# Moving the values' scale and projections of two attentions within a five-stage decoder kernel

## The edit

The maximum of the values moves on VectorE from behind the low-rank normalisation to the last step of the feed-forward; its scale follows the layer norm instead of the key evacuations. TensorE's transposes of the maxima and the spreading of the scales move ahead of the query and key projections, and the self-attention's value projections are interleaved with the transposes of CN, two tiles behind, in banks 6 and 7 of PSUM. ScalarE's evacuations follow. `keep_warm` moves up, takes a bank, multiplies a constant, and is called in four more places: at the last steps of the feed-forward (5 products each) and around the transposes of the maxima (4 and 6). In the self-attention's loop of 16 units, the weight scaling goes to unit 2 and the query padding to unit 13, and the first step of the cross-attention no longer waits for the last unit; the second does.

```diff
@@ -690,17 +690,19 @@

             for s in range(NT):
                 copy_T(2, s, s)
-            for s in range(NT):
-                act.wait_ge(S["cnT_psum"], s + 1)
-                a.activation(CNT[:, s * P:(s + 1) * P], ps[:, s % 2, 0:P], ACT.Identity, scale=lng[:, 0:1], bias=lnb[:, 0:1]).then_inc(S["cnT_ready"], 1)
+            act.wait_ge(S["vstat_psum"], 2)
+            a.activation(svrow[:, :, :], ps[:, 7, :].rearrange("p (a c) -> p a c", a=4), ACT.Copy).then_inc(S["vrow_ready"], 1)
+            for s in range(NT + 2):
+                if s < NT:
+                    act.wait_ge(S["cnT_psum"], s + 1)
+                    a.activation(CNT[:, s * P:(s + 1) * P], ps[:, s % 2, 0:P], ACT.Identity, scale=lng[:, 0:1], bias=lnb[:, 0:1]).then_inc(S["cnT_ready"], 1)
+                if s >= 2:
+                    t = s - 2
+                    act.wait_ge(S["v4_psum"], t + 1)
+                    a.activation(V4[:, t, :, 0:HD], ps[:, 6 + t % 2, 0:D].rearrange("p (h c) -> p h c", h=H), ACT.Copy).then_inc(S["v4_ready"], 1)
             for j in range(8):
                 act.wait_ge(S["upq_psum"], j + 1)
                 a.activation(QT4[:, j % 4, (j // 4) * 512:(j // 4 + 1) * 512], ps[:, 2 + 2 * (j % 3), :], ACT.Copy).then_inc(S["upq_ready"], 1)
-            act.wait_ge(S["vstat_psum"], 2)
-            a.activation(svrow[:, :, :], ps[:, 1, :].rearrange("p (a c) -> p a c", a=4), ACT.Copy).then_inc(S["vrow_ready"], 1)
-            for t in range(NT):
-                act.wait_ge(S["v4_psum"], t + 1)
-                a.activation(V4[:, t, :, 0:HD], ps[:, 2 + t % 2, 0:D].rearrange("p (h c) -> p h c", h=H), ACT.Copy).then_inc(S["v4_ready"], 1)

             def route_exp(lo, hi, count):

...
@@ -793,6 +795,11 @@
             T = nc.tensor
             pe.wait_ge(S["const_ready"], 17)

+            def keep_warm(bank, count):
+
+                for _ in range(count):
+                    T.matmul(ps[:, bank, :], identb[:, :], identb[:, :].unsqueeze(1).to_broadcast([P, 4, P]), start=True, stop=True)
+
             def to_T(m, s, src, ready, count):

                 c = m * NT + s + 1
@@ -875,6 +882,8 @@
                     last.then_inc(S["h3_psum"], 1)
                 if s >= 2:
                     u = s - 2
+                    if s >= NT - 2:
+                        keep_warm((s + 1) % 2, 5)
                     pe.wait_ge(S["qh_ready"], u + 1)
                     if u >= 1:
                         pe.wait_ge(S["qhT_ready"], u)
@@ -888,44 +897,48 @@
                         last = T.matmul(ps[:, 7, 0:D], QHT[:, u % 2, k, :], w2t[:, k, :], start=(k == 0), stop=(k == KF - 1))
                     last.then_inc(S["out3_psum"], 1)

+            keep_warm(0, 4)
+            pe.wait_ge(S["vmax_ready"], 1)
+            for k in range(KD):
+                last = T.transpose(ps[:, 6, k * P:(k + 1) * P], vmax[:, k * P:(k + 1) * P], identf[:, :])
+            last.then_inc(S["vstat_psum"], 1)
+            keep_warm(0, 6)
             pe.wait_ge(S["low_loaded"], 16 * 9)
             for s in range(NT + 1):
                 if s < NT:
                     to_T(2, s, XN[:, s, :], S["xn_ready"], 3 * NT + s + 1)
                 if s >= 1:
                     project(2, s - 1, s - 1, 2 + (s - 1) % 4, wdown2, 2 * LOW, S["low_psum"], S["cn_ready"], 2 * (s - 4))
-            for s in range(NT):
-                pe.wait_ge(S["cn_ready"], 2 * (s + 1))
+            pe.wait_ge(S["vscale_ready"], 4)
+            for a in range(2):
+                for k in range(KD):
+                    last = T.matmul(ps[:, 7, (a * KD + k) * P:(a * KD + k + 1) * P], svb[:, a * KD + k, :], identf[:, :], start=True, stop=True)
+            last.then_inc(S["vstat_psum"], 1)
+            for s in range(NT + 2):
+                if s < NT:
+                    pe.wait_ge(S["cn_ready"], 2 * (s + 1))
+                    if s >= 2:
+                        pe.wait_ge(S["cnT_ready"], s - 1)
+                    T.transpose(ps[:, s % 2, 0:P], CN[:, s, :], identf[:, :]).then_inc(S["cnT_psum"], 1)
                 if s >= 2:
-                    pe.wait_ge(S["cnT_ready"], s - 1)
-                T.transpose(ps[:, s % 2, 0:P], CN[:, s, :], identf[:, :]).then_inc(S["cnT_psum"], 1)
-            pe.wait_ge(S["cnT_ready"], NT)
+                    t = s - 2
+                    pe.wait_ge(S["cnT_ready"], t + 1)
+                    if t >= 2:
+                        pe.wait_ge(S["v4_ready"], t - 1)
+                    elif t == 1:
+                        pe.wait_ge(S["vrow_ready"], 1)
+                    T.matmul(ps[:, 6 + t % 2, 0:D], CNT[LOW:P, t * P:(t + 1) * P], wuv[LOW:P, :], start=True, stop=True).then_inc(S["v4_psum"], 1)
             for j in range(8):
                 half, g = j // 4, j % 4
                 cols = slice(half * 512, (half + 1) * 512)
                 if j >= 3:
                     pe.wait_ge(S["upq_ready"], j - 2)
                     pe.wait_ge(S["upk_ready"], j - 2)
+                if j == 2:
+                    pe.wait_ge(S["v4_ready"], NT)
                 bank = 2 + 2 * (j % 3)
                 T.matmul(ps[:, bank, :], wupq[0:LOW, g, :, :].rearrange("p r c -> p (r c)"), CNT[0:LOW, cols], start=True, stop=True).then_inc(S["upq_psum"], 1)
                 T.matmul(ps[:, bank + 1, :], wupk[LOW:P, g, :, :].rearrange("p r c -> p (r c)"), CNT[LOW:P, cols], start=True, stop=True).then_inc(S["upk_psum"], 1)
-
-            pe.wait_ge(S["vmax_ready"], 1)
-            for k in range(KD):
-                last = T.transpose(ps[:, 0, k * P:(k + 1) * P], vmax[:, k * P:(k + 1) * P], identf[:, :])
-            last.then_inc(S["vstat_psum"], 1)
-            pe.wait_ge(S["vscale_ready"], 4)
-            for a in range(2):
-                for k in range(KD):
-                    last = T.matmul(ps[:, 1, (a * KD + k) * P:(a * KD + k + 1) * P], svb[:, a * KD + k, :], identf[:, :], start=True, stop=True)
-            last.then_inc(S["vstat_psum"], 1)
-            for t in range(NT):
-                if t == 0:
-                    pe.wait_ge(S["upq_ready"], 7)
-                    pe.wait_ge(S["upk_ready"], 7)
-                if t >= 2:
-                    pe.wait_ge(S["v4_ready"], t - 1)
-                T.matmul(ps[:, 2 + t % 2, 0:D], CNT[LOW:P, t * P:(t + 1) * P], wuv[LOW:P, :], start=True, stop=True).then_inc(S["v4_psum"], 1)

             def heads4(buf, g, b, lo, hi):

...
@@ -1044,6 +1050,9 @@
                     h, q = n % H, n // H
                     if h == 0:
                         pe.wait_ge(S["q5pad_ready"], 2 * max(q + 1, 2))
+                    if n == 1:
+                        pe.wait_ge(S["oq4_ready"], G4)
+                        pe.wait_ge(S["uq5_ready"], 2)
                     if n >= 3:
                         pe.wait_ge(S["exp5_ready"], n - 2)
                     for c in range(2):
...
@@ -1338,6 +1347,8 @@
                     v.tensor_scalar(QH[:, s % 2, :], g3, -ROUND, None, ALU.add).then_inc(S["qh_step"], 1)
                     dve.wait_ge(S["qh_step"], 2 * s + 2)
                     dve.sem_inc(S["qh_ready"], 1)
+                if s == NT:
+                    v.tensor_reduce(vmax[:, :], KV[:, :, D:2 * D].rearrange("p t c -> p c t"), AX.X, ALU.max, apply_absolute_value=True).then_inc(S["vmax_ready"], 1)
                 if s >= 1:
                     u = s - 1
                     dve.wait_ge(S["out3_psum"], u + 1)
@@ -1348,6 +1359,16 @@
             norm_stats(3, NT, 2 * NT)

             norm(3)
+
+            dve.wait_ge(S["vstat_psum"], 1)
+            v.tensor_reduce(vm2[:, :], ps[:, 6, 0:D].rearrange("p (k c) -> p k c", k=KD), AX.X, ALU.max).then_inc(S["vscale_ready"], 1)
+            dve.wait_ge(S["vscale_ready"], 1)
+            v.tensor_scalar(svrv[:, 0, :], vm2[:, :], 1.0 / 127, 1e-8, ALU.mult, ALU.max).then_inc(S["vscale_ready"], 1)
+            dve.wait_ge(S["vscale_ready"], 2)
+            v.reciprocal(svrv[:, 1, :], svrv[:, 0, :]).then_inc(S["vscale_ready"], 1)
+            dve.wait_ge(S["vscale_ready"], 3)
+            v.tensor_copy(svb[:, :, :], svrv[:, :, :].rearrange("p a k -> p (a k)").unsqueeze(2).to_broadcast([P, 4, P])).then_inc(S["vscale_ready"], 1)
+

             for s in range(NT + 1):
                 if s < NT:
@@ -1363,21 +1384,11 @@
                         c = 2 * (s - 1) + k
                         v.tensor_scalar(CN[:, s - 1, k * LOW:(k + 1) * LOW], ps[:, 2 + (s - 1) % 4, k * LOW:(k + 1) * LOW], mv4[:, c, 0:1], rs4[:, c:c + 1],
                                         ALU.subtract, ALU.mult).then_inc(S["cn_ready"], 1)
-            v.tensor_reduce(vmax[:, :], KV[:, :, D:2 * D].rearrange("p t c -> p c t"), AX.X, ALU.max, apply_absolute_value=True).then_inc(S["vmax_ready"], 1)
             v.tensor_reduce(kone[:, :], identf[:, :].rearrange("p (r c) -> p c r", r=4)[:, HD:HD + 4, :], AX.X, ALU.add).then_inc(S["const6_ready"], 1)
             dve.wait_ge(S["const6_ready"], 5)
             for j in range(8):
                 dve.wait_ge(S["upk_psum"], j + 1)
```

(45 more changed lines are left out.)

## The program it belongs to

```python
x = x + _L0_ffn_ref(_layernorm(x), w1, w2)              # feed-forward, quantized activations

cq = _layernorm(x @ W_dq);  ckv = _layernorm(x @ W_dkv)   # x: layer norm of x; 64 wide each
Q = cq @ W_uq;  K, V = split(ckv @ W_ukv)                 # second self-attention, 16 heads of 16
scores = einsum('bhqd,bhkd->bhqk', q, k) / 4, causal
x = x + (softmax(scores) @ v) @ W_o.T

kv = cond @ Wkv + bkv                                     # cross-attention, 1,024 keys for every query
s = max(max(abs(v), axis=keys) / 127, 1e-8)               # one scale for each value column
v = clip(round(v / s), -127, 127) * s
x = x + (quantized_softmax(q @ k.T) @ v) @ Wp + bp

x = x + _L1_ffn_ref(_layernorm(x), ...)                   # 32 routed experts
```

## Baseline

| what | before |
|---|---|
| time, median of 3 runs (lowest to highest) | 616.46 us (614.73 to 626.12) |
| the profiled execution: its own time | 617.81 us |
| the profiled execution: its span | 616.1 us |
| mean granted TensorE clock, share of full speed | 0.888 |
| TensorE matmul / weight load busy | 448.3 us / 292.4 us |
| VectorE busy | 466.4 us (76%) |
| ScalarE busy | 300.4 us (49%) |
| GpSimd busy | 273.2 us (44%) |

### One profiled run, no edit

The page is one execution under the profiler, slowest core; times in us unless marked ns, Lnnn a source line. Parts: engine busy times, 40 slices in busy tenths (PEclk is TensorE's granted clock), DMA queues, the critical chain, the costliest instruction groups (busy, mean ns, idle before and its releaser), DMA issues.

```text
span 616.1 us, 10585 instructions
## 1 busy us (share of the span) xinstructions
PE 448.3 (73%) x3712; PEld 292.4 (47%) x3712; DVE 466.4 (76%) x972; ACT 300.4 (49%) x549; POOL 273.2 (44%) x347
## 2 busy tenths in 40 slices
PE   2967662657888778578887788877777768988781
PEld 1525441335446555334444454544345426767671
DVE  6698999897828975989989989899999762422145
ACT  1451421453430065378877878688896104443330
POOL 6441819997345064402334142334201136888850
PEclk9997795895768999989879988799989798999996
DMA  8750000003300000169989998999999369995545
GB/s 296 211 188 1 0 1 1 1 1 76 61 1 1 1 2 3 36 117 175 179 146 188 172 178 156 162 170 181 177 183 169 120 201 301 259 228 106 89 74 188
DMA packets 186100, 73.89 MB, mean 120 GB/s; under 512 B 159104, under 2 KB 183616, under 8 KB 186048
## 3 DMA queue, kind: packets, MB, share of 16 engines
q1 hardware_dynamic: 181056, 65.35, 50.5%
q0 software_dynamic: 4992, 7.87, 6.8%
HBM read 27.56 MB, written 7.88 MB: 58 GB/s over the span
## 4 chain that ended last, share of the span: by engine, by line
DVE 50%; PE 21%; issue 10%; DMA 9%; POOL 5%; ACT 3%; SPq 1%; DVEq 0%; POOLq 0%; ACTq 0%
DVE nm L1566 20%; DMA sums<-A,slot_token 5%; DVE AT L1388 4%; PE ps L811 4%; DMA A<-in 2%; POOL A L609 2%; PE ps L973 2%; PE ps L1050 2%; PE ps L910 2%; POOL sums L619 2%; DVE b L1572 1%; PE ps L830 1%; PE ps L985 1%; DVE AT L1260 1%; DVE A L346 1%
## 5 line engine op out<-in xcount | busy, mean ns | idle before, releaser
L757 ACT ACTIVATE A<-ps,b,sq 128x1024 int16<-128x1024 f32 x128 | 154.0, 1203 | 41.0 <-DVE b L1572 36.2
L1566 DVE TENSOR_REDUCE nm<-ps 128x1 f32<-128x1024 f32 x128 | 154.9, 1210 | 9.7 <-PE ps L1050 9.6
L1050 PE MATMUL ps<-big,ctx_sb 128*128 128x512 bf16 x256 | 84.1, 413 | 45.5 <-ACT A L757 39.9
L1060 PEld LDWEIGHTS ps<-VI,A 128*128 128x128 f16 x1024 | 44.9, 98 | 41.4 <-DMA A<-A 11.9
L1636 DVE TENSOR_TENSOR AT<-AT,ps 128x128 f32<-128x128 f32 x32 | 9.1, 286 | 59.6 <-ACT AT L773 59.4
L1050 PEld LDWEIGHTS ps<-big,ctx_sb 128*128 128x128 bf16 x256 | 19.5, 102 | 71.8 <-ACT A L757 51.8
L1060 PE MATMUL ps<-VI,A 128*128 128x16 f16 x1024 | 45.4, 171 | 5.8 <-DMA A<-A 5.8
L609 POOL DMA_INDIRECT A<-x_rows,slot_token x32 | 34.9, 1089 | 22.6 <-DVE big L1560 13.1
L619 POOL DMA_INDIRECT sums<-A,slot_token x24 | 38.8, 1616 | 11.3 <-issue 5.8
L547 POOL TENSOR_SCALAR veps<-mv 128x1 f32<-128x1 f32 (+1 forms) x15 | 3.5, 231 | 80.3 <-DVE mv L1402 80.3
L718 ACT ACTIVATE A<-ps 128x768 f32<-128x768 f32 x22 | 16.6, 808 | 43.2 <-PE ps L987 43.2
(11 more groups left out here) (298 smaller groups left out, 1074.3 us busy)
## 6 DMA issues: line engine op xcount, KB each, us to landing
A<-in SPq DMA_DIRECT2D x32, 256.0 KB, 3.6
A<-in SPq DMA_DIRECT2D x32, 128.0 KB, 4.2
A<-in SPq DMA_DIRECT2D x2, 1024.0 KB, 14.1
sums<-zeros SPq DMA_DIRECT2D x4, 512.0 KB, 5.3
A<-A SPq DMA_TRANSPOSE x128, 3.3
A<-sums SPq DMA_DIRECT2D x8, 256.0 KB, 4.8
X<-in SPq DMA_DIRECT2D x1, 1024.0 KB, 6.0
big<-in SPq DMA_DIRECT2D x1, 1024.0 KB, 8.6
```

The source lines that it names most:

```text
L757: a.activation(Y5[:, n % YB, :], ps[:, 2 * (n % 3):2 * (n % 3) + 2, :], ACT.Exp, scale=sq5[:, q, h:h + 1], bias=b5[:, n % 4:n % 4 + 1], ac ...
L1050: done = T.matmul(ps[:, 2 * (n % 3) + c, :], QT5[:, q % 2, h // 2, h % 2, :], KT5[:, h // 2, c * 512:(c + 1) * 512], start=True, stop=True)
L1060: done = T.matmul(ps[:, 6 + q % 2, h * HD:(h + 1) * HD], PT5h[:, m % YB, k, :], VI[:, k, h * HD:(h + 1) * HD], start=(k == 0), stop=(k == 7))
L1566: v.tensor_reduce(nm5[:, n % 4:n % 4 + 1], ps[:, 2 * (n % 3):2 * (n % 3) + 2, :].rearrange("p a c -> p (a c)"), AX.X, ALU.max, negate=True ...
```

## Forecast, written ahead of the run

The prediction took the kernel for a relay with no engine saturated, each step waiting for the last. 10.7 - 3.5 + 2.5 = about 9.7 us before the scores, plus about 2 us at the hand-over, gave 604.7 us, range 600.5 to 609.5.

## Measured

Faster: a run takes 1.1% less time than it did.

| what | before | changed |
|---|---|---|
| time, median of 17 runs each (lowest to highest) | 616.46 us (611.11 to 626.12) | 608.21 us (604.80 to 613.31) |
| ratio to before, 95% interval | | 0.9888 [0.9860, 0.9915] |
| the profiled execution: its own time / span | 617.81 / 616.1 us | 605.82 / 604.1 us |
| mean granted TensorE clock | 0.888 | 0.929 |

The kernel is 1.1% faster: 6.9 us of 616.5, by the interval 5.2 to 8.6 us. Three of the 17 executions of the kernel before (622.8 to 626.1 us) were slow ones, and the ratio leaves them out; that is why the two medians are 8.3 us apart and the ratio gives 6.9.

A forecast was written before the change was run, and what follows sets the result against it.

The forecast's parts named there:

- within 2%: Outcome for the whole kernel's time: a change of no more than 2% either way, given a chance of 0.52.
- 10.7 us lie between the last key evacuation and the scores: Before the self-attention's scores: taking out the values' scale work and eight projections is worth at most 10.7 us.
- The first six value projections hide behind VectorE's normalisation, the last two add about 2 us: Ahead of the query and key projections: six interleaved value projections cost nothing, the last two about 2 us.
- strongest way to the other side: Half clock through interleaved work, TensorE the bound, about 0.9 us more per tile, feed-forward's end 2 us later: about 614 us.
- Maximum and scale stick out by 1.5 us, the fillers cost little: Feed-forward's end and layer norm: maximum costs about 0.5 us, scale operations about 1 us; fillers cost TensorE little.
- Denser work may keep the clock up, 2.5 us with the first scores: First projections: up to 3 us saved by a kept-up clock, counted at half, and about 1 us in first scores.
- The hand-over gives about 2 us: Into the cross-attention: scaling (0.57 us) vanishes in a wait, first scores overlap the last units; about 2 us gained.
- The later stages keep their own pace: After the changed stretches: pace unchanged, so some 11.7 us of gain should reach the end.

## Afterwards

### Why the prediction was right in direction and too large in size

The prediction was 604.7 us with a range of 600.5 to 609.5 us; the median measured is 608.2 us, and the ratio, set on the 616.46 us that the forecast started from, gives 609.6 us, at the slow edge of the range. It put the odds highest on "within 2%", and the time moved by 1.1%, faster and clear of noise. It counted 11.7 us of gain; the changed stretches show 8.7 us in one profiled execution of each kernel, and 6.9 us (5.2 to 8.6) reached the time.

**Main cause of the measured gain.** The scale work of the cross-attention's values (transposing their maxima, turning these into scales, spreading the scales into rows) stood between the key projections and the self-attention's scores, and left that path. From the last residual of the feed-forward to the first score product the kernel took 37.25 us before and 31.04 us after. With the value projections put back behind the keys, so that only the scale work, the maximum and the fillers remained moved, it took 31.15 us; with all of the change but the fillers, 31.15 us as well. So moving the scale work gives the 6 us. About 3 us of them are the scale work itself (2.95 us between the last key evacuation and the first value projection), and 2.5 us are the eight value projections, which took 7.12 us at half clock behind the wait for the scales and 4.6 us with the scales moved and the projections at their old place.

Two smaller parts add to it. From first score product to last maximum 31.07 us became 29.37 us: in the first 5 us of this stretch the granted clock was 0.54 before and 1.00 after. And the hand-over to the cross-attention, from the rounding of its queries to its first maximum, takes 10.25 us in place of 11.90 us in every trace with the new order, with the rest of the change or without it.

This is shown in the stretches: from the feed-forward's second residual to the last score maximum it takes 95.1 and 95.3 us in the two kernels with the old order of the scale work and 86.3 to 89.6 us in the six with the new. How much of it reaches the time is less sure: the kernel with everything changed but the hand-over is 3.6 us (0.9 to 6.3) faster than before, and the kernel before with the new hand-over alone 7.2 us (3.2 to 11.2), so the times do not share the gain out between the two.

**"10.7 us lie between the last key evacuation and the scores": right.** 10.61 us of it went.

**"The first six value projections hide behind VectorE's normalisation, the last two add about 2 us": the step that failed.** None of them hid. With the projections between the transposes of the normalised tiles the first query projection starts 21.48 us after the last residual; with them behind the keys, the rest as changed, 16.94 us: they cost 4.5 us, where 4.6 us is what all eight take by themselves. The prediction saw that VectorE paced that loop before and took the pace as given. But TensorE reaches the loop only at 161.8 us, after waiting 2.2 us for VectorE to free banks of the low-rank projections and after spreading the scales, when VectorE has normalised five of the eight tiles. From there it has a transpose and a projection for each of eight tiles; VectorE is done at 164.6 us and TensorE is busy with them until 171.8 us, from 166 us on at a granted clock of 0.51. Between the last normalised tile and the first query projection lie 6.0 us, where there were 1.1 us: 4.9 us, not 2. An estimate from these numbers puts 2.3 us of it on the half clock (from 166.1 us to the first query projection at 170.7 us) and the rest on the late start. The prediction named a case close to this, TensorE as the bound at half clock, as its strongest way to the other side, and gave it too little weight. It is not a clean loss, however. With the projections cut to 16 of 256 columns the scores came only 1.9 us sooner, because the query projections then met the half clock instead.

**"Maximum and scale stick out by 1.5 us, the fillers cost little": right in sum.** The feed-forward's stretch grew by 0.9 us, the normalisation behind it by 0.7 us. But the maximum accounts for only 0.3 us of the first: without the new fillers the feed-forward's stretch takes 27.26 us as against 26.95 us before, and 27.83 us with them.

**"Denser work may keep the clock up, 2.5 us with the first scores": right in sum, not for its reason.** The query and key projections gained 1.25 us and the first maxima 1.70 us. But without any of the new fillers the stretch to the scores took 31.15 us as against 31.04 us, and the scores to the last maximum the same 29.37 us: the fillers bought nothing. The clock fell to half in the changed kernel too, from 166 to 173 us, over the value and the first query projections.

**"The hand-over gives about 2 us": right at its place.** It gave 1.65 us at the seam. In the times, the changed kernel without it stood at 0.9942 of before and with it at 0.9888, and the hand-over alone at 0.9883 [0.982, 0.995]; the last asks for more than the seam shows. The cross-attention's steps took 206.2 and 207.7 us in the two traces with the old hand-over and 201.3 to 205.8 us in the six with the new, but the difference lies in six steps of 127, whose length goes with TensorE's clock; the others take 189.3 and 189.4 us with the old hand-over and 188.7 to 190.4 us with the new. So the hand-over does not speed up these steps themselves; whether it moves the falls of the clock, or the executions profiled differ by chance, stays open.

**"The later stages keep their own pace": not so, 8.7 us in the traces and 6.9 us in the time.** The stretch from the last score maximum to the rounding of the cross-attention's queries, whose program is untouched up to the weight scaling, took 37.06 and 37.05 us in the two traces with the old order of the scale work, and 36.7, 38.9, 39.0, 40.0 and 41.2 us in five with the scale moved. It is longer where TensorE's clock falls to half: it was at half clock for none of the stretch in the traces with 36.7, 37.05 and 37.06 us, and for 6.8 to 13.7 us in the four others. That is 2.1 us on average given back, the size of what is missing. With eight fillers put into TensorE's waits there it took 38.1 us, with 3.4 us at half clock. That the clock makes the length is shown; that the change makes the clock fall is not, by two traces against six.

### What to carry to other kernels

Work that only shares an engine with the path, and feeds nothing on it, is worth taking out first. Here the pause went, and with it most of the slow clock: between the last residual and the last score maximum TensorE was at half clock for 28 us in the two kernels with the old order and for 6.8 to 14.6 us in the six with the new. "Hidden behind another engine" has to be added up for the engine whose work is to be hidden, from the moment when it can start: here eight transposes and eight projections on TensorE, starting when five of eight tiles were already normalised, outlasted the normalisation that was to cover them. And a gain of 8 us in one stretch of a 600 us kernel is read from landmarks in the traces, because the time swings by as much from one execution to the next: here the executions of the kernel before that the ratio counts took 611 to 620 us.

### What the runs showed of the hardware

- TensorE's clock goes with the swing between executions. In one series of the kernel before, an execution of 613.0 us had a mean granted clock of 0.906, one of 620.9 us 0.879. The traces show one place of it. Just behind the border between two tiles of queries, the cross-attention's next scores wait behind a projection of the following queries, and VectorE behind them. In the trace of the kernel before, at one such border the granted clock was 0.50 over the step, and the wait was this:

```profile
313.79 2.08 PE L973 MATMUL ps<-wq,A 128*128 128x256 f32 x4
...
316.76 1.22 DVE L1566 TENSOR_REDUCE nm<-ps 128x1 f32<-128x1024 f32 x1 [2.59 <-PE ps L1050]
```

  The step between two maxima is then 4.05 us; with the clock at 1.00 it is 1.73 us. Six steps of this kind make most of the difference between the eight traces, in which the stretch from first to last maximum takes 201.3 to 207.7 us.
- The clock can fall while TensorE is fully busy: in the changed kernel TensorE's last idle time of over 1 us ends at 157.1 us, it has no idle time from 163 us on, and it is at half clock from 166 to 173 us. From there it is at 1.00 again, without having paused. The Trainium skill, "TensorE: Matmul & The Clock Gate", Part 1: "the default state is throttled, and activity releases the throttle." The trace agrees with the second half, the granted clock rising from 0.51 to 1.00 under steady work; the fall under steady work is not in that sentence.
- A maximum over 2,048 values a partition takes VectorE 3.62 us when neighbouring reads lie 512 words apart (the values' maximum, 256 results), and 2.29 us when they lie side by side (the feed-forward's row maxima, L1306 before, 8 results). The Trainium skill, "Vector Engine (DVE) Microarchitecture Reference", section "Measured stream behaviour on trn2", puts hopping at every element at about 0.65 cycles more for each, measured there on a two-source operation; for one read alternating between two regions it found no such cost. An estimate from that page is 2,048 x 0.65 / 0.96 GHz = 1.4 us more; measured, 1.33 us. No run here separates the order of reading from the number of results.
